# One transposed layout for both graph layers, and one visit to the matrix where both can be served

## The chip, the cores and the metric

The kernel runs on one core of one Trainium2 chip. The metric is device time in microseconds. Three runs of the kernel before are given, and one profiled execution of it, from which all rows below are taken.

## What is computed

`x` is 8192 x 64 and `adj` is 8192 x 8192, both float32, so `adj` is 268 MB and stays in device memory. `adj` has few non-zero entries, but it is stored and read densely. Two residual layers follow one another, each ending in a layer norm over the 64 features. Cut to what matters:

```python
# layer 0
Ax = adj @ x
x  = layernorm(x + 1.0 - 0.1 * x - 0.01 * sum(x * Ax, axis=1))          # called h from here on
# layer 1, A = adj without its diagonal, d = diag(adj)
node_support = concat[(A > 0) @ h, (A < 0) @ h]
edge_output  = gru(node_support, h, edge weights)
hw  = h @ W
att = softmax over columns of where(A > 0, e_plus, where(A < 0, e_minus, -9e15))
edge_support = (att * A) @ hw           # e_plus, e_minus: one number per row, from (A > 0) @ hw and (A < 0) @ hw
node_output  = gru(edge_support, h, node weights)
out = layernorm(h + d * edge_output + d * node_output)
```

Layer 1 needs `h` of all 8192 rows for any one of its rows, and a row of `h` needs its whole row of `adj`. Since the logit of an entry depends on its row and its sign alone, the softmax needs for each row only the sums `A @ h`, `(A > 0) @ h` and the number of positive entries. Both kernels take the matrix to have no negative entries off the diagonal; they count signs as they go, and at the end a flag starts a second, complete sweep for both signs if that was wrong.

## The kernel before, in words

Each engine (PE multiplies matrices, DVE, ACT and POOL work elementwise, SP issues loads) has its own instruction list, in order; semaphores couple them. `layer0` and `layer1` are two stages, and each reads the whole of `adj` once.

**Layer 0** (`layer0`) goes through `adj` by rows: 64 tiles of 128 rows (four groups `g` of 32 rows, taken 2048 rows apart, on partitions 32g to 32g+31), each in four strips of 2048 columns. SP loads a strip by four DMAs of 256 KB, one for each group (`load`, L214 to L218), into `ring`, which holds eight strips. PE makes the matching piece of `x @ x.T` (L398, L399, x split into a high and a low part), DVE multiplies it by the strip and adds up each row (L466), ACT takes the signs and adds them up (L342). After every eight tiles `norm` turns the sums into h, ACT makes the rounded half of h (`split_h`) and stores h to a scratch tensor `h_rows` in device memory through its own queue (L314).

**Layer 1** (`Sweep` with `signs=1`) goes through `adj` by 16 blocks `k` of 512 rows, each in eight units `u`. A unit is 512 rows by four groups of 256 columns; SP loads it by four DMAs of 512 KB (`load_unit`, L120), of 1 KB runs, into a quarter of the same `ring`, in the order g = 0, 1, 2, 3. POOL clears the diagonal in every unit that holds a piece of it and multiplies by one elsewhere (L672). DVE transposes 32 x 32 squares, half a unit at a time, into `at` (L711), so that columns of `adj` lie on partitions. ACT makes a 0/1 `mask` (L941) and adds it up. PE adds up `A @ h` in float32, two accumulators of 64 partitions that alternate (L1027), and `(A > 0) @ h` with h as two rounded parts (L1038). Beside the products of block k runs a chain of small steps for block k-1 (`weave` puts each at a fixed half-unit): evacuation, counts, softmax, two GRU cells, layer norm, store. The chain reads h back from `h_rows` twice, by `staged_rows` and `rows`, through ACT's queue.

The order of loads is the order of SP's list; nothing else issues loads of `adj`. A load waits until the part of `ring` that it overwrites has been consumed (`gram_free` and `s_sign` in layer 0, `turned` in layer 1).

```python
for u in range(U):                                  # Sweep.sync, layer 1
    sp.wait_ge(s["turned"], k * (2 * U) + 2 * (u + 1 - slots))
    load_unit(sp, b, prefix, k, u)
```

Of the kernel before, what the change touches and what calls it, by code (L numbers as in the profile page):

```python
# [5 lines left out]
P = 128  # L6
Q = 32
G = P // Q
# [15 lines left out]


def carry(eng, s_carry):


    eng.sem_inc(s_carry, 1)
# [3 lines left out]

# [10 lines left out]

def build_gnn(nc, x, adj, w_gat, a_gat, w_ih_e, w_hh_e, b_ih_e, b_hh_e, w_ih_n, w_hh_n, b_ih_n, b_hh_n, out):
    N = adj.shape[0]
    GQ = N // G
    C = GQ // Q
    NB = N // P
    assert N % 2048 == 0 and x.shape[1] == D  # L50


    STRIP = 4 * BANK
    SPT = N // STRIP
    RING = 8
    TPB = RING // SPT
    LNG = min(8, C)
    BODIES = LNG // TPB
    GROUPS = C // LNG
    XG = C // 4  # L60


    K = N // BANK
    UC = 8
    U = C // UC
    SLOTS = min(4, U)
    HC = UC // 2
    H = 2 * U
    RB = BANK // Q


    scratch = nc.dram_tensor("h_rows", (Q, G * C, D + 1), F32, kind="Internal").ap()
    stack = ExitStack()

    def sem(name):
        return stack.enter_context(nc.semaphore(name))

    def keep(name, shape, dt):
        return stack.enter_context(nc.sbuf_tensor(name, shape, dt))

    with stack:

        h = keep("h", [P, C, D + 1], F32)
        parts = keep("parts", [P, C, 2, D], F32R)
        ones = keep("ones", [P, P], F32R)
        one = keep("one", [P, 1], F32)
        ring = keep("ring", [P, RING, STRIP], F32)
        ident = keep("ident", [P, P], F32)  # L90
        flag = keep("flag", [1, 1], I32)
        wT = keep("wT", [D, 2, D], F32)
        a12 = keep("a12", [D, 2], F32)
        wie = keep("wie", [P, 2, 3, D], F32)
        whh = keep("whh", [D, 3, 2 * D], F32)
        w2 = keep("w2", [P, 3, D], F32)

        w_edge = keep("w_edge", [P, 2, D], F32)
        w_node = keep("w_node", [P, 2, D], F32)
        va = keep("va", [P, 2, 2], F32)  # L100
        pick = keep("pick", [P, 1], F32)
        two = keep("two", [P, D], F32)
        dnat = keep("dnat", [P, NB], F32)
        bias = keep("bias", [P, 2, 3], F32)
        brz = keep("brz", [P, 2], F32)
        bhn = keep("bhn", [P, 1], F32)
        not_diag = keep("not_diag", [P, K * U // 2, Q], F32)
        power = keep("power", [P, LNG], F32)

        s_carry = sem("carries_waits")  # L110
        s_nd = sem("not_diag_made")
        s_scr = sem("h_stored")
        s_raw = {prefix: [sem(f"{prefix}unit_loaded{i}") for i in range(SLOTS)] for prefix in ("f_", "g_")}

        v = dict(locals())
        layer0(nc, v)
        layer1(nc, v)


def load_unit(sp, v, prefix, k, u):  # L120

    RB, UC, GQ, slot = v["RB"], v["UC"], v["GQ"], u % v["SLOTS"]
    raw = unit_view(v, slot).rearrange("p (f m) -> p f m", f=RB)
    for g in range(G):
        sp.dma_start(
            raw[Q * g:Q * g + Q, :, :],
            v["adj"][bass.ds(k * BANK, BANK), GQ * g + UC * Q * u:GQ * g + UC * Q * (u + 1)].rearrange(
                "(f ii) m -> ii f m", ii=Q)).then_inc(v["s_raw"][prefix][slot], 16)


def unit_view(v, slot):

    return v["ring"][:, 2 * slot:2 * slot + 2, :].rearrange("p r m -> p (r m)")


def layer0(nc, v):


    (N, GQ, C, STRIP, SPT, RING, TPB, LNG, BODIES, GROUPS, XG) = (
        v[k] for k in "N GQ C STRIP SPT RING TPB LNG BODIES GROUPS XG".split())  # L140
    (x, adj, h, parts, ones, one, ring, ident, wT, a12, wie, whh, w2, va, pick, bias, brz, bhn,
     power, sem, scratch, two, dnat, s_carry) = (
        v[k] for k in ("x adj h parts ones one ring ident wT a12 wie whh w2 va pick bias brz bhn "
                       "power sem scratch two dnat s_carry").split())

    with ExitStack() as ctx:
        def sb(name, shape, dt):
            return ctx.enter_context(nc.sbuf_tensor(name, shape, dt))

        high2 = sb("high2", [P, N], F32R)
        low2 = sb("low2", [P, N], F32R)
        pair = sb("pair", [P, 2, P], F32R)

        weighed = sb("weighed", [P, STRIP], F32)
        wstage = weighed[:, :].rearrange("p (a d) -> p a d", d=D)
        signs = sb("signs", [P, STRIP], BF16)
        outer = sb("outer", [P, C, SPT], F32)
        rowsign = sb("rowsign", [P, C, SPT], F32)  # L160
        wihn = sb("wihn", [D, 3, D], F32)
        lsum = sb("lsum", [P, 4, LNG], F32)
        sq = weighed[:, 0:LNG * D].rearrange("p (c d) -> p c d", d=D)
        ps = ctx.enter_context(nc.psum_tensor("ps", [P, 2, 4, BANK], F32))
# [307 lines left out]


def layer1(nc, v):

# [654 lines left out]
```

## Time and profile before

| | us |
|---|---|
| three runs | 2596.84, 2608.81, 2649.73 (median 2608.81) |
| span of the profiled execution | 2620.7 |
| PE busy (matmul) | 1694.2 (65%) |
| DVE busy | 1422.8 (54%) |
| ACT busy | 1170.0 (45%) |
| POOL busy | 126.7 (5%) |
| read from device memory | 543.59 MB |

The span runs from the first to the last instruction of the slowest (here the only) core, and lies 0.5% above the median of the runs. "Busy" is the share of the span in which at least one instruction of the engine was at work. An engine that is not the bottleneck may idle freely, so the table alone does not say what sets the time.

### The profile page before, as it was taken

To read this page: it belongs to the slowest core of one execution; us is meant where nothing else is said; L and a number is where in the kernel's file an instruction comes from. 1 tells how busy PE (TensorE), PEld (TensorE's weight loads), DVE (VectorE), ACT (ScalarE), POOL (GpSimd) and SP (SyncE) were. 2 spreads that over 40 slices of the span, in tenths; PEclk is the share of its full clock that TensorE was granted. 3 is DMA by queue.
4 is the path that set the end of the run, shared out by engine and by line. 5 is a ranking of instruction groups with operands and counts; after the bars stand their busy time and mean duration, and the time that the engine had idled before them with its cause. 6 is when DMAs were issued, how large, how long until landed. Compare 5 with 4: busy or idle time off the path is not lost. (4 is left out here: it accounts for less than half of the span.)

```text
span 2620.7 us, 26888 instructions
## 1 busy us (share of the span) xinstructions
PE 1694.2 (65%) x6262; PEld 888.5 (34%) x6262; DVE 1422.8 (54%) x1465; ACT 1170.0 (45%) x1351; POOL 126.7 (5%) x171
## 2 busy tenths in 40 slices
PE   6546554545546545544677787777777787777775
PEld 5334333334334433333222232323332332332332
DVE  4445554545555454545445555565556655655654
ACT  4444444444435444443344444444444444444442
POOL 0000000000000000000000000000000000000000
PEclk8778777777778777777788898889889898889887
DMA  9999999999999999999999999999999999999992
GB/s 187 220 223 225 225 229 226 229 225 229 221 222 226 221 225 220 224 221 215 200 198 204 206 204 205 203 202 205 206 205 207 208 205 206 206 206 208 207 210 52
DMA packets 367091, 548.14 MB, mean 209 GB/s; under 512 B 71136, under 2 KB 333280, under 8 KB 334304
## 3 DMA queue, kind: packets, MB, share of 16 engines
q1 hardware_dynamic: 336144, 539.10, 105.1%
q10 hardware_dynamic: 30928, 8.83, 2.2%
q8 instruction: 7, 0.11, 0.0%
q14 instruction: 12, 0.10, 0.0%
HBM read 543.59 MB, written 4.23 MB: 209 GB/s over the span
## 5 line engine op out<-in xcount | busy, mean ns | idle before, releaser
L466 DVE SCALAR_TENSOR_TENSOR weighed<-ring,ps 128x2048 f32<-128x2048 f32 x256 | 585.7, 2288 | 555.9 <-PE ps L399 287.8
L711 DVE STREAM_TRANSPOSE at<-ring 128x2048 f32<-128x2048 f32 x256 | 579.9, 2295 | 559.1 <-POOL ring L672 547.1
L398 PE MATMUL ps<-high,pair 128*128 128x512 f32 x1024 | 498.6, 487 | 557.0 <-ACT pair L325 496.0
L1027 PE MATMUL ps<-at,h 128*64 128x512 f32 x2048 | 599.5, 708 | 324.0 <-DVE at L711 250.5
L941 ACT ACTIVATE mask<-at 128x2048 fp32r<-128x2048 uint32 x256 | 489.3, 1911 | 694.0 <-DVE at L711 687.1
L342 ACT ACTIVATE signs<-ring 128x2048 bf16<-128x2048 f32 x256 | 489.1, 1911 | 551.4 <-DMA ring<-in_adj 544.9
L398 PEld LDWEIGHTS ps<-high,pair 128*128 128x128 f32 x1024 | 238.7, 233 | 690.0 <-DVE weighed L466 501.9
L399 PE MATMUL ps<-low,pair 128*128 128x512 f32 x1024 | 468.2, 457 | 0.0
L1027 PEld LDWEIGHTS ps<-at,h 128*64 128x64 f32 x2048 | 146.3, 153 | 593.5 <-DVE at L711 368.7
L1038 PE MATMUL ps<-mask,parts 128*128 128x512 f32 x1024 | 333.4, 451 | 8.0 <-ACT mask L941 7.9
L1038 PEld LDWEIGHTS ps<-mask,parts 128*128 128x128 f32 x1024 | 190.5, 207 | 291.1 <-issue 179.4
L399 PEld LDWEIGHTS ps<-low,pair 128*128 128x128 f32 x1024 | 237.9, 232 | 50.3
L672 POOL TENSOR_TENSOR ring<-ring,not_diag 128x256 f32<-128x256 f32 x128 | 93.1, 728 | 1228.5 <-DMA ring<-in_adj 1207.9
L264 POOL TENSOR_TENSOR lsum<-lsum,power 128x8 f32<-128x8 f32 x8 | 13.1, 1639 | 1220.1 <-DVE lsum L449 1220.1
L342 ACT ACTIVATION_READ_ACCUMULATOR signs<-ring x256 | 47.7, 186 | 0.0
L941 ACT ACTIVATION_READ_ACCUMULATOR mask<-at (+1 forms) x256 | 47.7, 186 | 0.0
L325 ACT CAST pair<-high 64x128 fp32r x64 | 19.1, 298 | 39.1 <-ACT signs L342 24.0
L1085 PE MATMUL ps<-sums,w_edge 128*64 128x512 f32 x64 | 35.5, 636 | 0.0
L1088 PE MATMUL ps<-wsum,w_node 128*64 128x512 f32 x64 | 35.5, 636 | 0.0
L313 ACT CAST parts<-h x8 | 4.9, 618 | 65.2 <-DVE h L451 65.2
L1073 PE MATMUL ps<-ident,prob 128*64 128x128 f32 x128 | 18.4, 289 | 11.8 <-DVE prob L811 11.7
L968 ACT ACTIVATE tr<-ps,brz 128x512 f32<-128x512 f32 x16 | 11.0, 687 | 24.9 <-PE ps L1088 24.9
(132 smaller groups left out, 656.2 us busy)
## 6 DMA issues: line engine op xcount, KB each, us to landing
ring<-in_adj SPq DMA_DIRECT2D x1024, 256.0 KB, 31.3
ring<-in_adj SPq DMA_DIRECT2D x512, 512.0 KB, 13.1
h_rows<-h ACTq DMA_DIRECT2D x32, 65.0 KB, 8.9
stage<-h_rows ACTq DMA_DIRECT2D x64, 32.5 KB, 8.5
h<-in_x SPq DMA_DIRECT2D x16, 128.0 KB, 5.7
nat<-h_rows ACTq DMA_DIRECT2D x64, 32.0 KB, 8.2
out<-yo ACTq DMA_DIRECT2D x16, 128.0 KB, 10.0
weighed<-in_L_gnn_w_ih_e ACTq DMA_DIRECT2D x4, 48.0 KB, 3.7
```

The source lines that it names most:

```text
L325: nc.scalar.copy(pair[half, t % 2, :].rearrange("p (g q) -> p g q", g=G), src[half, :].bitcast(F32).rearrange("p (g m) -> p g m", g=G)[:, ...
L342: nc.scalar.activation(signs[:, :], ring[:, slot, :], ACT.Sign, accum_out=rowsign[:, :, :].rearrange("p c s -> p (c s)")[:, bass.ds(unit, ...
L398: nc.tensor.matmul(o, pair[:, t % 2, :], high2[:, cols], start=True, stop=False)
L399: last = nc.tensor.matmul(o, pair[:, t % 2, :], low2[:, cols], start=False, stop=True)
L466: nc.vector.scalar_tensor_tensor(out=weighed[:, :], in0=ring[:, slot, :], scalar=1.0, in1=ps[:, slot % 2, :, :].rearrange("p b n -> p (b n ...
L672: nc.gpsimd.tensor_tensor(out=diag, in0=diag, in1=b["not_diag"][:, bass.ds(k * (U // 2) + u // 2, 1), :].to_broadcast([P, UC, Q]), op=ALU. ...
L711: nc.vector.transpose(b["at"][:, slot, :, :].rearrange("p c (f q) -> p f c q", q=Q), raw[:, :, HC * part:HC * part + HC, :]).then_inc(s["t ...
L941: nc.scalar.activation(b["mask"][:, half % 2, :, :].rearrange("p c i -> p (c i)"), b["at"][:, half % 4, :, :].rearrange("p c i -> p (c i)" ...
L1027: last = mm(o, h[:, c, 1:], b["at"][:, slot, cl, :], start=c < 2, stop=c >= H * HC - 2)
L1038: last = mm(ps[:, 3 * i + ACC_S, :], parts[:, c, :], b["mask"][:, mslot, cl, :], **ends)
L1085: mm(ps[lo, bank, :], b["w_edge"][:, t, :], sums[:, 0, :], start=True, stop=signs == 1)
L1088: mm(ps[hi, bank, :], b["w_node"][:, t, :], wsum[:, 0, :], start=True, stop=True, skip_group_check=True).then_inc(s["gates"], 1)
```

## The change

Both stages now use one layout, the transposed one. The unit is 512 rows (block `k`) by a window `w` of 2048 columns, 4 MB; group g of 32 partitions takes 512 neighbouring columns, in runs of 2 KB. `ring` holds three units. A unit is worked off in four steps of 128 x 2048 elements. DVE transposes a step in place, in `ring`; PE and ACT read it there, as runs of 32 elements.

There are three kinds of unit. `Plan` writes the order out:

- a first pass over k = 0 to 15: (k, w) with w >= k // 4 is FIRST: it serves layer 0 only, since h of its columns is not known yet. With w < k // 4 it is BOTH: h of window w is known already (four blocks of layer 0 make a window), and one visit adds up `A @ x` and `A @ h` by one matmul with 128 stationary columns (x and h side by side in `xh`), and the masked sum as well. Layer 1's partial sums of blocks 4 to 15 go to device memory (`partial`).
- a second pass over the units that were FIRST, as SECOND, for layer 1; the partial sums come back and are added on POOL (`add_saved`).

Four units of each of the 16 blocks are visited in the first pass (40 FIRST, 24 BOTH) and 40 in the second: 104 units of 4.19 MB, in 416 steps, where before two whole readings are 128 times 4.19 MB. Layer 0's `x @ x.T` (L398, L399) and DVE's weighing of whole strips (L466) are gone; layer 0 takes `A @ x`, multiplies by the transposed x once per block (`weigh`) and adds up by 20 one-column matmuls (`outer_sums`). The count of positive entries is now made by PE (bfloat16 matmuls of 32 stationary columns, `masked`). In a BOTH step ACT makes two sign passes, the mask and the sum of signs. `h_rows` and its stores and reloads are gone from the normal path: h stays in SBUF and is copied out of `xh` (`rows_of_h`). The diagonal is cleared on POOL in the 16 SECOND units that hold it. Loads are split: SP issues groups 0 and 1, ACT groups 2 and 3. POOL's queue takes the weights, rows of x, the partial sums and the output. There are no loops any more: every engine's list is written out. The sweep for both signs stays behind the flag.

The core of the diff:

```diff
+            kinds = [(FIRST, w) for w in range(k // 4, W)] + [(BOTH, w) for w in range(k // 4)]
...
+            block = self.block(len(self.chains), number, k, [(SECOND, w) for w in range(k // 4, W)])
+            block.chain = at = max(block.end + 2, at + 10)
...
+def load_groups(eng, v, unit, groups):
+
+    for g in groups:
+        eng.dma_start(
+            v["ring"][Q * g:Q * g + Q, unit.region, :, :],
+            v["adj"][BANK * unit.k:BANK * unit.k + BANK,
+                     WIN * unit.w + BANK * g:WIN * unit.w + BANK * g + BANK].rearrange("(f i) m -> i f m", i=Q)
+        ).then_inc(v["s_ld"][unit.region], 16)
...
+def half_free(v, eng, unit):
+
+    last = v["plan"].units[unit.u - REGIONS].end
+    eng.wait_ge(v["s_products"], last + 1)
+    eng.wait_ge(v["s_masks"], last + 1)
...
+def sync_program(sp, v):
...
+    for unit in plan.units[REGIONS:]:
+        half_free(v, sp, unit)
+        load_groups(sp, v, unit, (0, 1))
...
+    def add_saved(block):
+        b = saved_before(plan, block)
+        pool.wait_ge(v["s_saved_loaded"][b % 2], 16 * (b // 2 + 1))
+        pool.wait_ge(v["s_lows"], 2 * (block.i + 1))
+        gp.tensor_tensor(out=v["lows"][:, :], in0=v["lows"][:, :], in1=v["sav"][:, b % 2, :],
+                         op=ALU.add).then_inc(v["s_lows_summed"], 1)
...
+def scalar_program(act, v):
...
+    for u in range(REGIONS):
+        if u < plan.W:
+            load_x(act, v, u, (2, 3))
+        load_groups(act, v, plan.units[u], (2, 3))
...
+        act.wait_ge(v["s_turned"], n + 1)
+        if n >= 2:
+            act.wait_ge(v["s_masked"], n - 1)
+        if step.kind == FIRST:
+            sc.activation(v["signs"][n % 2][:, :, :].rearrange(chunked, i=Q), at, ACT.Sign,
+                          accum_out=v["sign_sum"][:, column:column + 1]).then_inc(v["s_masks"], 1)
+        else:
+            sc.activation(v["mask"][:, n % 2, :, :].rearrange(chunked, i=Q), at.bitcast(U32), ACT.Sign,
+                          accum_out=v["seen"][:, column:column + 1]).then_inc(v["s_masks"], 1)
+        if step.kind == BOTH:
+            earlier = plan.both_until(n - 1)
+            if earlier:
+                act.wait_ge(v["s_scanned"], earlier)
+            sc.activation(v["junk"][:, :].rearrange("p (f c i) -> p f c i", f=RB, i=Q), at, ACT.Sign,
+                          accum_out=v["sign_sum"][:, column:column + 1]).then_inc(v["s_scanned"], 1)
...
+    for n in range(plan.tail):
+        if n < plan.total:
+            scan(plan.steps[n])
+        unit = plan.by_unit_end.get(n - 2)
+        if unit and unit.u + REGIONS < len(plan.units):
+            half_free(v, act, plan.units[unit.u + REGIONS])
+            load_groups(act, v, plan.units[unit.u + REGIONS], (2, 3))
...
+    def products(step):
...
+        pe.wait_ge(v["s_turned"], n + 1)
...
+        for i in range(CPS):
+            c, rhs = CPW * step.w + CPS * step.m + i, columns(step, i)
+            if step.kind == BOTH and not (step.opens_masked and i == 0):
+                last = mm(ps[:, bank, :], both[:, c, :], rhs, start=False, stop=end and i == CPS - 1,
+                          skip_group_check=True)
+            elif step.kind == BOTH:
+                mm(ps[LO, bank, :], xh[:, c, 0, :], rhs, start=False, stop=False, skip_group_check=True)
+                last = mm(ps[HI, bank, :], xh[:, c, 1, :], rhs, start=True, stop=False, skip_group_check=True)
+            elif step.kind == FIRST:
+                o = ps[LO, bank, :] if i % 2 == 0 else ps[HI, other, :]
+                last = mm(o, xh[:, c, 0, :], rhs, start=step.opens and i < 2, stop=end and i >= CPS - 2,
+                          skip_group_check=True)
+            else:
+                o = ps[LO, bank, :] if i % 2 == 0 else ps[HI, bank, :]
+                last = mm(o, xh[:, c, 1, :], rhs, start=step.opens and i < 2, stop=end and i >= CPS - 2,
+                          skip_group_check=True)
+        last.then_inc(v["s_products"], 1)
...
+    def masked(step):
...
+        pe.wait_ge(v["s_masks"], n + 1)
+        if step.kind != FIRST:
...
+            for i in range(CPS):
+                c = CPW * step.w + CPS * step.m + i
+                last = mm(ps[:, bank, :], parts[:, c, :], v["mask"][:, n % 2, i, :],
+                          start=step.opens_masked and i == 0, stop=end and i == CPS - 1, skip_group_check=True)
...
+            for i in range(CPS):
+                marks = v["signs"][n % 2][:, i, :]
+                if step.kind == BOTH:
+                    marks = v["mask"][:, n % 2, i, :].bitcast(BF16)[:, 1::2]
+                last = mm(ps[Q * i:Q * i + Q, COUNTS, :], v["ones32"][:, :], marks, start=step.opens, stop=end,
+                          skip_group_check=True, tile_position=(0, Q * i))
...
+    for n in range(plan.tail):
+        if n < plan.total:
+            products(plan.steps[n])
+        if 1 <= n <= plan.total:
+            masked(plan.steps[n - 1])
...
+    def turn(step):
+        unit = step.unit
+        if step.m == 0:
+            loaded(v, dve, unit)
+            if unit.diagonal:
+                dve.wait_ge(v["s_diagonal_out"], plan.diagonals.index(unit) + 1)
+        square = v["ring"][:, unit.region, :, CPS * Q * step.m:CPS * Q * (step.m + 1)].rearrange(
+            "p f (c q) -> p f c q", q=Q)
+        ve.transpose(square, square).then_inc(v["s_turned"], 1)
```

## Rows read from the trace of the kernel before

**Rows 1.** By stretch: length, busy PE, PEld, DVE, ACT, POOL; granted clock, DMA share, GB/s.

```profile
0.00:1206.00 1206.00, 648.80 (x2285) 468.21 (x2286) 625.13 (x603) 556.03 (x663) 16.39 (x26) 0.78 1.03 222
...
1280.00:2560.00 1280.00, 980.57 (x3748) 389.32 (x3748) 731.42 (x772) 572.02 (x639) 102.31 (x136) 0.88 1.15 205
2560.00:2621.00 61.00, 36.19 (x134) 16.33 (x130) 29.00 (x59) 16.47 (x22) 3.44 (x4) 0.70 0.21 40
```

**Rows 2.** Page: packets, and DMA issues (line, queue, count, KB, us to landing).

```profile
DMA packets 367091, 548.14 MB, mean 209 GB/s; under 512 B 71136, under 2 KB 333280, under 8 KB 334304
...
ring<-in_adj SPq DMA_DIRECT2D x1024, 256.0 KB, 31.3
ring<-in_adj SPq DMA_DIRECT2D x512, 512.0 KB, 13.1
...
weighed<-in_L_gnn_W_gat ACTq DMA_DIRECT2D x1, 16.0 KB, 3.1
```

**Rows 3.** What SP's queue waited for: us in total, times, longest.

```profile
SPq L29 <- DVE weighed L466: 573.2, 213, 15.2
...
SPq L125 <- DVE at L711: 6.4, 2, 5.5
```

**Rows 4.** Line 125, layer 1's loads: issue time, ns, min/median/max.

```profile
L125 SPq DMA_DIRECT2D ring<-in_adj x512: 311/2389/12438, 1205.7 to 2560.4; - x171
```

**Rows 5.** DMA queues from 930 to 941 us: packets, MB, share of 16 engines.

```profile
q1 hardware_dynamic: 444, 2.41, 102.4%
```

**Rows 6.** The same from 942 to 947 us, while h rows are stored.

```profile
q1 hardware_dynamic: 198, 1.07, 76.4%
q10 hardware_dynamic: 184, 0.27, 26.3%
```

**Rows 7.** By stretch, columns as in rows 1: two moments of layer 1, both while ACT's queue loads rows of h.

```profile
1339.20:1341.20 2.00, 2.00 (x12) 0.98 (x12) 0.84 (x1) 0.42 (x2) 0.74 (x1) 1.00 1.19 186
...
1416.20:1418.20 2.00, 0.00 (x0) 0.00 (x0) 1.81 (x3) 0.71 (x1) 0.00 (x0) 1.00 1.16 268
```

**Rows 8.** Groups by line and form: busy us, mean ns | idle before, releasers.

```profile
L1027 PE MATMUL ps<-at,h 128*64 128x512 f32 x2048 | 599.5, 708 | 324.0 <-DVE at L711 250.5 <-DVE wsum L737 72.6
...
L711 DVE STREAM_TRANSPOSE at<-ring 128x2048 f32<-128x2048 f32 x256 | 579.9, 2295 | 559.1 <-POOL ring L672 547.1 <-PE ps L1027 6.2 <-DVE pcount L750 2.9
...
L941 ACT ACTIVATE mask<-at 128x2048 fp32r<-128x2048 uint32 x256 | 489.3, 1911 | 694.0 <-DVE at L711 687.1 <-PE ps L1038 6.9
...
L1038 PE MATMUL ps<-mask,parts 128*128 128x512 f32 x1024 | 333.4, 451 | 8.0 <-ACT mask L941 7.9
...
L941 ACT ACTIVATION_READ_ACCUMULATOR mask<-at x240 | 44.7, 186 | 0.0
...
L1061 PE MATMUL ps<-va,sums 64*128 64x1 f32 x128 | 17.6, 256 | 2.0 <-DVE sums L744 2.0
...
L824 DVE TENSOR_TENSOR wsum<-ps,wsum 64x512 f32<-64x512 f32 x16 | 11.1, 695 | 2.5 <-PE ps L1073 2.1
...
L411 DVE TENSOR_TENSOR low<-ps,high 128x512 f32 x16 | 10.8, 690 | 13.8 <-ACT high L285 13.8
```

**Rows 9.** Order of time on PE from 1800 us: start, length, what.

```profile
1802.17 1.20 PE L1038 MATMUL ps<-mask,parts 128*128 128x512 f32 x4 [0.18 <-ACT mask L941]
1803.30 1.94 PE L1027 MATMUL ps<-at,h 128*64 128x512 f32 x8
1805.17 1.20 PE L1038 MATMUL ps<-mask,parts 128*128 128x512 f32 x4
```

**Rows 10.** The same at 2527 us, after PE had idled.

```profile
2527.84 3.68 PE L1027 MATMUL ps<-at,h 128*64 128x512 f32 x8 [3.16 <-DVE at L711]
```

**Rows 11.** Order of time at the start, SP's queue: the loads of x.

```profile
0.80 12.41 SPq L210 DMA_DIRECT2D h<-in_x  x16
```

**Rows 12.** Order of time at the end: last big products, last instruction.

```profile
2583.99 1.20 PE L1038 MATMUL ps<-mask,parts 128*128 128x512 f32 x4
...
2614.32 0.14 DVE L597 CAST flag<-miss 1x1 int32<-1x1 f32 x1
```

More of the change, by code:

```diff
@@ L23 @@
 AX = mybir.AxisListType.X
-def carry(eng, s_carry):
-    eng.sem_inc(s_carry, 1)
+WIN = 2048
+RB = BANK // Q
+CPW = WIN // P
+STEPS = 4
+CPS = CPW // STEPS
+REGIONS = 3
+LO, HI = slice(0, D), slice(D, P)
+FIRST, BOTH, SECOND = "first", "both", "second"
+MASKED, COUNTS, SMALL, TURN = 4, 5, 6, 7
+GATE_R, GATE_IN, GATE_HN, STATE = 4, 5, 6, 7
 class Chain:
@@ L42, in after, with __init__ @@
         self.eng.wait_ge(self.sem, self.base + self.n)
+class Step:
+    def __init__(self, n, unit, kind, k, w, m, block):
+        self.n, self.unit, self.kind, self.k, self.w, self.m, self.block = n, unit, kind, k, w, m, block
+        self.opens = self.opens_masked = False
+class Unit:
+    def __init__(self, u, kind, k, w, block, first):
+        self.u, self.kind, self.k, self.w, self.block, self.first = u, kind, k, w, block, first
+        self.end = first + STEPS - 1
+        self.region = u % REGIONS
+        self.diagonal = kind == SECOND and w == k // 4
@@ new lines, with __init__, block, both_until @@
+class Block:
+    def __init__(self, i, number, k, first, end):
+        self.i, self.number, self.k, self.first, self.end = i, number, k, first, end
+class Plan:
+    def __init__(self, N):
+        self.N, self.W, self.K, self.C = N, N // WIN, N // BANK, N // P
+        W, K = self.W, self.K
+        self.steps, self.units, self.visit, self.chains = [], [], [], []
+        number = 0
+        for k in range(K):
+            kinds = [(FIRST, w) for w in range(k // 4, W)] + [(BOTH, w) for w in range(k // 4)]
+            self.visit.append(self.block(len(self.visit), number, k, kinds))
+            number += 1
+        self.first_steps = len(self.steps)
+        order = []
+        for a, b in ((0, W - 1), (1, W - 2)):
+            if a < b:
+                order += [4 * x + j for j in range(4) for x in (a, b)]
+        order += [k for k in range(K) if k not in order]
+        at = 0
+        for k in order:
+            block = self.block(len(self.chains), number, k, [(SECOND, w) for w in range(k // 4, W)])
+            block.chain = at = max(block.end + 2, at + 10)
+            self.chains.append(block)
+            number += 1
+        self.total = len(self.steps)
+        self.tail = at + 16
+        self.by_chain = {b.chain: b for b in self.chains}
+        self.by_end = {b.end: b for b in self.visit}
+        self.by_first = {b.first: b for b in self.visit}
+        self.by_unit_end = {u.end: u for u in self.units}
+        self.diagonals = [u for u in self.units if u.diagonal]
+        self.saved = [b for b in self.visit if b.k >= 4]
+    def block(self, i, number, k, kinds):
+        block = Block(i, number, k, len(self.steps), len(self.steps) + STEPS * len(kinds) - 1)
+        masked = False
+        for kind, w in kinds:
+            unit = Unit(len(self.units), kind, k, w, block, len(self.steps))
+            self.units.append(unit)
+            for m in range(STEPS):
+                step = Step(len(self.steps), unit, kind, k, w, m, block)
+                step.opens = step.n == block.first
+                if kind != FIRST and not masked:
+                    step.opens_masked = masked = True
+                self.steps.append(step)
+        return block
+    def both_until(self, n):
+        return sum(s.kind == BOTH for s in self.steps[:n + 1])
@@ L81, in build_gnn @@
-    with stack:
[L85 to L117, printed above, removed]
@@ L551, in layer1 @@
+                vector_program(dve, v)
+        full = Sweep(nc, v)
+        flag = v["flag"]
         with nc.Block() as block:
```

1482 lines of the change are left out of this document (909 added, 573 removed).

## The prediction, made before the change was built

> **What bounds the kernel now.** I began with the stretches of the span [rows 1]. The core moves 222 GB/s through layer 0 and 205 GB/s through layer 1, with a DMA share of 1.03 and 1.15; PE is busy for 54% of layer 0 and 77% of layer 1, and no other engine for more. So loading sets the pace in both. What SP waited for says how [rows 3]: in layer 0 it waited 573.2 us for DVE to free strips and refilled each at once, with a load landing 31.3 us after its issue [rows 2], so the ring was always queued full. In layer 1 it waited only 6.4 us for a free place; there each issue took 2389 ns (median) although the shortest took 311 [rows 4]: SP was held in the issue itself by a full queue. An engine that gets faster gains nothing; fewer bytes, or more bytes per microsecond, do.
>
> Is it the 16 DMA engines that are full? Compare 930 to 941 us, where SP's queue q1 alone moves 2.41 MB in 11 us (219 GB/s) for a share of 102.4% [rows 5], with 942 to 947 us, where ACT's queue q10 stores h beside it [rows 6]: q1 still moves 1.07 MB in 5 us (214 GB/s), but for a share of 76.4%, and the total is 268 GB/s. A quarter of the engines' time had been waiting in the path of the loads. In layer 1 there are moments with a second stream of loads, reads of h rows on ACT's queue, and they differ: 186 GB/s at 1339 us, 268 at 1416 [rows 7]. Both streams go through the partition groups 0 to 3 in turn; I read the two values as the streams meeting in one half of the partitions, or being in different halves. That reading is an inference.
>
> **The change, part by part.**
>
> *Bytes.* 104 units in place of 128: 436.2 MB for 536.9. With x read twice, the output and the partial sums out and back (2.1 + 2.1 + 2.1 + 3.1 + 3.1 MB) 448.8 MB in place of 548.1 [rows 2]. The h rows that go (160 DMAs) were part of those.
>
> *Rate.* SP now loads groups 0 and 1 (partitions 0 to 63), ACT groups 2 and 3 (64 to 127), at the same time, in runs of 2 KB, between the 8 KB and 1 KB of before. If the two streams hinder each other, the rate lies between 205 and 222, say 213 GB/s. If they run in different halves, the nearest row is 268, with a small second stream of 256-byte rows that itself is slow; two equal streams of 2 KB runs should do better, and I take 300, bounds 268 and 390 (390 would be a little under twice 205). At 300 a step of 1.05 MB takes 3.5 us, at 213 4.9.
>
> The Trainium skill, page "SBUF — State Buffer", sections "Door 1: The DMA port swizzle" and "Can I just issue two DMAs to hit both halves?", says that partitions 0 to 63 reach only 8 of 16 ports, some 218 GB/s (the rate of rows 1 and 5 agrees), but also that two concurrent DMAs on the two halves gained only 6% over one. By 6% the rate would be about 226 GB/s and the time some 2010 us. Rows 6 and 7 at 268 speak against that limit.
>
> *PE.* In layer 1 a half-unit runs 1.13 us of masked and 1.87 us of float32 products from start to start [rows 9], 3.0 together, at the high clock; each float32 pair of 64 columns overlaps (2048 records of 708 ns are busy for 599.5 us [rows 8]). A SECOND step is that: 3.0. A FIRST step has the 1.87 and four count matmuls of 32 columns; no row shows these. They cost 0.25 if they run side by side as the 64-column ones do, 1.13 if one after another as the masked ones: 2.1 to 3.0, I take 2.5. A BOTH step has four float32 matmuls of 128 columns, which have no partner to overlap with: twice 1.87 less a hand-over, 3.6; with 1.13 masked and the counts, 5.0 to 5.8, I take 5.4. Small work in the first pass, per block: 20 one-column matmuls, two records each, of 0.14 (17.6 us over 128 [rows 8]), 5.5, and turning x: 7. In the second pass the chain stays about what it was: L1027 and L1038 are busy for 932.9 us [rows 8] in the 1380 from the first load of layer 1 [rows 4] to the last big product [rows 12], so some 865 in the stretch of 1280, where PE is busy for 980.57 [rows 1]; 115 are left, 7 a block, 8 with gaps. Layer 0's x @ x.T goes, from cover of the loads: worth nothing by itself.
>
> *Reading in place.* PE now streams runs of 32 elements, 2 KB apart. No row shows that on PE; DVE reads and writes such runs at the cost of plain ones (L411, 690 ns, beside L824, 695 [rows 8]). I take 0; the upper bound, half speed, is a rival below.
>
> *DVE and ACT.* A transpose takes 2.3 us, a sign pass 1.91 + 0.19 [rows 8]. DVE has 2.3 a step and, as in layer 1, some 11 us a block of chain (731 us less the transposes in 1280 us): under PE in every kind of step but FIRST, where they are level and loading is slower. ACT has 2.1, in a BOTH step 4.2, under PE's 5.4.
>
> *Moved steps and new waits.* ACT issues half of the loads. An issue that finds room takes 0.31 to 0.78 us (L210: 16 in 12.41 [rows 11]); two a unit are under 1.6 us in four steps, within ACT's slack. The wait `half_free` stands before them: if it is late, the next scan is queued behind it, and PE's masked products behind that; it is placed two steps after the unit it asks about, so I cost it at 0 while PE lags less than two steps. In the opening ACT stands before 14 DMAs, and a queue took some five of 512 runs (13.1 us to landing at 2.4 an issue [rows 2, 4]), so the first scans wait for about 9 MB: I add 20 us for x (12.4 at the rate of rows 11) and this. PE's masked products of step n stand behind the products of step n+1, so at a unit's end they wait for the next load; nothing but the next-but-one scan waits for them. On POOL the clearing of the diagonal, now for 16 units, waits for its load with `add_saved`, `widen`, the roots and the stores queued behind; in the second pass the chain has ten steps (35 us) for a block, which covers this. POOL's clearing before every diagonal unit of layer 1 stood between load and transpose but inside the load time: 0. Written-out lists must be fetched: no row prices it. It is 0 if fetching runs ahead, and 140 us if PE stood still 45 times (a guess) for the 3.1 us in which 16 KB landed [rows 2]; I take 25.
>
> *Sum, against the profiled span of 2620.7.* Opening 20. Blocks 0 to 3, all FIRST, 64 steps at 3.5 (loads): 224. Blocks 4 to 15: PE needs 96 x 2.5 + 96 x 5.4 + 12 x 7 = 842, loads 192 x 3.5 = 672: PE is late, 842. Second pass: PE 160 x 3.0 + 16 x 8 = 608, loads 560 and 42 for the small transfers = 602: level, 608. The end: the last chain after its last big product took 29 us [rows 12]; 30. Together 1724. Not all PE time is at the high clock: layer 1 was granted 0.88 [rows 1], and a burst after idling ran its 1.94 us in 3.68 [rows 10]. PE idles less now; at 0.95, half-way, the 842 + 608 grow by 76. With the 25 for fetching: 1825 us of span. The median of the runs is 0.9955 of the span, hence **1817 us**.
>
> What is late next is PE, no longer the loads: with loads for nothing the sum would fall only by blocks 0 to 3, some 50 us.
>
> **The rivals.** *(A) Two queues load no faster than one.* For it: the 186 of rows 7; ACT issues its half later than SP, so that the halves may follow one another. Against: rows 6 and the 268. Then 448.8 MB at 213 are 2107, with 30 for the end 2137 of span, and blocks 12 to 15 do not change this (PE 82 a block, loads 79): 2130 us. By the skill's 6% it would be the 2010 above. *(B) Engines hand over badly*: FIRST and SECOND steps near balance on three engines in strict order, BOTH at 5.8, the clock at 0.88, fetches at their bound: 1724 + 48 + 38 + 200 (1450 / 0.88) + 140, about 2150 at worst, 1950 in the middle. *(C) PE streams the strided runs at half speed*: 1.87 more in a FIRST and a SECOND step, 3.6 in a BOTH: 598 + 346, hence 2760, slower than before; it decides from a factor of about 1.8. Only DVE's rows speak against it. *(D) The flag goes up* and the second sweep runs: above 3000, since layer 1 took 1400 for one sign; the counts now come from other sums, but by exact integers.
>
> **How the numbers follow.** Forecast (loads beside each other, PE the bound) 0.65; A 0.20; B 0.10; C 0.04; D 0.01. The likeliest case's own range, with the bounds of the counts (76 down, 86 up), the rate (268: +90; 390: -50) and the clock (-76, +100), is 1690 to 1960. The range takes in A: 1700 to 2140. Faster by over 2% (about what a measurement of this kernel can tell from no change) are all but C, D and a bit of B: 0.93; within 2%: 0.02; slower 0.05.
>
> **What would show it.** Right: GB/s of 260 or more in the first 250 us; BOTH stretches with PE busy over 0.9, at a clock near 1 and GB/s falling there; DMA share clearly under 1 late in the first pass. A: GB/s flat at 205 to 225 and PE waiting for DVE, DVE for loads, throughout. C: float32 records much over 708 ns at full clock. B: no engine over 0.8 busy and no load late. The prediction is wrong if the first pass from block 4 on does not take about 59, 70 and 82 us a block in its three parts.

## The result, and the profile after

The changed kernel takes 1910.99 us (median of 4 runs, 1904.16 to 1923.95); the kernel before took 2625.81 us beside it. The ratio is 0.7324, 95% interval 0.7248 to 0.7401: faster by 27%. The forecast was 1817 us, 94 us too low; the measured time lies inside its range.

The page of the changed kernel: span, busy time, and from the 40 equal slices the granted clock and the rate, then the two queues that load.

```profile
span 1913.9 us, 18654 instructions
...
PE 1601.3 (84%) x7182; PEld 650.9 (34%) x7182; DVE 1176.2 (61%) x1039; ACT 1157.1 (60%) x1307; POOL 119.3 (6%) x157
...
PEclk9998899999999999999999999988888888888885
...
GB/s 282 236 320 316 321 338 264 295 294 277 269 230 273 251 244 269 242 218 250 248 219 242 237 287 251 221 217 209 207 211 213 201 224 202 225 200 226 172 9 7
DMA packets 240269, 450.46 MB, mean 235 GB/s; under 512 B 24496, under 2 KB 24512, under 8 KB 240176
...
q1 hardware_dynamic: 122256, 219.20, 48.6%
q10 hardware_dynamic: 114048, 219.17, 47.5%
```

Where 222 and 205 GB/s were the pace of whole layers [rows 1], the third to the sixth slice now move 316 to 338. Then the rate falls step by step to some 210, and the clock with it in the last third. I cut the span where VectorE turns the first step of a new stage: the opening ends at 24 us, FIRST blocks 0 to 3 at 256, blocks 4 to 15 at 1050; the second pass ends where its last turn is done, at 1843. By stretch, columns as in rows 1:

```profile
24.00:256.00 232.00, 170.13 (x948) 51.30 (x948) 146.48 (x73) 134.98 (x149) 3.06 (x4) 0.91 1.04 303
256.00:1050.00 794.00, 734.99 (x3342) 306.54 (x3339) 478.49 (x269) 584.34 (x616) 23.55 (x25) 0.97 1.06 259
1050.00:1843.00 793.00, 658.98 (x2749) 273.55 (x2749) 524.74 (x615) 425.79 (x523) 71.95 (x80) 0.90 0.98 212
1843.00:1914.00 71.00, 35.30 (x134) 17.87 (x130) 25.64 (x79) 12.01 (x22) 8.01 (x10) 0.60 0.04 10
```

Set beside the terms of the prediction (its 76 us for the clock shared out by length, 44 and 32):

| stretch | predicted | measured |
|---|---|---|
| opening and blocks 0 to 3 | 20 + 224 | 256 |
| blocks 4 to 15 | 842 + 44 | 794 |
| second pass | 608 + 32 | 793 |
| end | 30 | 71 |
| fetching instructions | 25 | no stretch of its own |
| span | 1825 | 1914 |

The first pass came out 80 us under its two terms, the second pass and the end 194 over. That the total misses by only 5% is partly luck: these two errors have opposite signs. So the question is the second pass: PE is busy for only 659 of 793 us there, while the DMA engines show a share of 0.98 at 212 GB/s, the rate of one queue before the change. That looks like loading. The experiments say that it isn't.

The two readings I started from, both in the trace. **Theory 1, turn-taking.** The loads of one unit come from two queues, and ACT issues its half later than SP. Here SP's half was issued at 1561.66, ACT's at 1567.03; from 1568.5 to 1571.5 us SP's queue alone moves data although both are waiting. At 133 us both move, and the sum is 360 (issue rows from the order of time; then the DMA queues of the two moments).

```profile
1561.66 0.99 SPq L294 DMA_DIRECT2D ring<-in_adj  x2
...
1567.03 0.86 ACTq L294 DMA_DIRECT2D ring<-in_adj  x2
```

```profile
DMA packets 300, 0.61 MB, mean 204 GB/s; under 512 B 1, under 2 KB 1, under 8 KB 300
...
q1 hardware_dynamic: 300, 0.61, 105.8%
```

```profile
DMA packets 1630, 3.24 MB, mean 360 GB/s; under 512 B 46, under 2 KB 46, under 8 KB 1630
...
q1 hardware_dynamic: 816, 1.64, 53.1%
q10 hardware_dynamic: 814, 1.61, 52.5%
```

**Theory 2, hand-overs.** One round of the second pass, where the row norm of one block (L1066 to L1079) and the softmax of the next (L1000 to L1011) stand in the same step of VectorE's list. VectorE first, then TensorE (start, length, what, and in brackets how long the engine had been idle and who ended it):

```profile
1533.29 4.49 DVE L910 STREAM_TRANSPOSE ring<-ring 128x2048 f32<-128x2048 f32 x2
1543.01 0.42 DVE L1066 TENSOR_TENSOR y<-ps,dnat 128x256 f32<-128x256 f32 x1 [5.23 <-PE ps L848]
...
1547.75 0.16 DVE L1011 TENSOR_SCALAR co<-pcount 128x4 f32<-128x4 f32 x1
1547.95 2.31 DVE L910 STREAM_TRANSPOSE ring<-ring 128x2048 f32<-128x2048 f32 x1
```

```profile
1535.63 3.68 PE L724 MATMUL ps<-ring,xh 128*64 128x512 f32 x8 [4.74 <-DVE ring L910]
...
1541.86 1.10 PE L848 MATMUL ps<-two,state 128*128 128x64 f32 x8
1542.90 1.94 PE L724 MATMUL ps<-ring,xh 128*64 128x512 f32 x8
1544.77 1.20 PE L741 MATMUL ps<-mask,parts 128*128 128x512 f32 x4
1550.31 3.42 PE L724 MATMUL ps<-ring,xh 128*64 128x512 f32 x8 [4.35 <-DVE ring L910]
```

Read it in order. VectorE is idle for 5.23 us, waiting for TensorE's L848, though the next turn is ready to be done (the last load of its unit had landed at 1526); it stands behind in the list. Then it works off both pieces for 4.9 us, and only then turns the next step, 2.31 us. TensorE has meanwhile run out of turned steps, idles for 4.35 us, and its next eight records take 3.42 us where they took 1.94 a step earlier: it comes back at the lower of its two clock levels (1.2 GHz in place of 2.4; the granted clock from 1550.3 to 1553.7 is 0.55), as it did in rows 10. There are two such idle stretches to a block's chain; in the second pass 27 of them last 4.3 to 5.4 us, 124 us together.

One more view of the same trace speaks for Theory 2 before any experiment: what VectorE's turns waited for in the second pass (L910, 1050 to 1843). Of loads it has one row, us and times:

```profile
  DMA ring<-in_adj: 1.3, 1
```

In blocks 4 to 15 the same row has 148.4 us. In the second pass the loads are simply there when VectorE comes to them, although the DMA engines are busy all the time.

### The profile page after: what moved, and what is told of

The parts are those of the page before. It is cut to its first block, busy times and chain, and to the rows that moved or that the text cites. A ratio compares the mean times of both kernels' runs of the same rounds, so it can differ in the third digit from the quotient of the medians.

```text
span 1913.9 us, 18654 instructions
## 1 busy us (share of the span) xinstructions
PE 1601.3 (84%) x7182; PEld 650.9 (34%) x7182; DVE 1176.2 (61%) x1039; ACT 1157.1 (60%) x1307; POOL 119.3 (6%) x157
## 2 busy tenths in 40 slices
DMA packets 240269, 450.46 MB, mean 235 GB/s; under 512 B 24496, under 2 KB 24512, under 8 KB 240176
## 4 chain that ended last, share of the span: by engine, by line
PE 56%; DVE 16%; DMA 15%; ACT 5%; issue 4%; ACTq 3%; POOL 1%; DVEq 0%
PE ps L713 18%; DMA ring<-in_adj 15%; PE ps L724 11%; PE ps L741 11%; DVE ring L910 8%; PE ps L720 5%; PE ps L752 3%; ACTq L303 2%; ACT mask L521 1%; ACTq L294 1%; ACT xn L567 1%; PE ps L823 1%; PE ps L848 1%; PE ps L797 1%; PE ps L816 1%
## 5 line engine op out<-in xcount | busy, mean ns | idle before, releaser
L910 DVE STREAM_TRANSPOSE ring<-ring 128x2048 f32<-128x2048 f32 x416 | 931.5, 2284 | 257.8 <-DMA ring<-in_adj 236.7
L521 ACT ACTIVATE mask<-ring 128x2048 fp32r<-128x2048 uint32 x256 | 489.1, 1911 | 404.5 <-PE ps L741 163.0
L724 PE MATMUL ps<-ring,xh 128*64 128x512 f32 x1280 | 361.1, 682 | 134.0 <-DVE ring L910 134.0
L720 PE MATMUL ps<-ring,xh 128*64 128x512 f32 x1280 | 341.2, 658 | 77.9 <-DVE ring L910 75.7
L518 ACT ACTIVATE signs<-ring 128x2048 bf16<-128x2048 f32 x160 | 305.8, 1911 | 153.0 <-DVE ring L910 94.4
L713 PE MATMUL ps<-ring,xh 128*128 128x512 f32 x744 | 352.5, 617 | 0.0
L724 PEld LDWEIGHTS ps<-ring,xh 128*64 128x64 f32 x1280 | 91.5, 149 | 302.2 <-DVE ring L910 160.1
L713 PEld LDWEIGHTS ps<-ring,xh 128*128 128x128 f32 x744 | 136.3, 193 | 167.2 <-issue 165.6
L527 ACT ACTIVATE junk<-ring 128x2048 bf16<-128x2048 f32 x96 | 181.8, 1894 | 0.0
L720 PEld LDWEIGHTS ps<-ring,xh 128*64 128x64 f32 x1280 | 83.3, 145 | 220.6 <-issue 125.8
L752 PE MATMUL ps<-signs,ones 128*32 128x512 bf16 x640 | 66.2, 404 | 0.0
L1066 DVE TENSOR_TENSOR y<-ps,dnat 128x256 f32<-128x256 f32 x16 | 6.8, 425 | 82.7 <-PE ps L848 82.7
L521 ACT ACTIVATION_READ_ACCUMULATOR mask<-ring 128x1 f32 x256 | 47.7, 186 | 0.0
L1052 DVE TENSOR_TENSOR xh<-ps,xh 128x512 f32<-128x512 f32 x16 | 11.1, 692 | 59.5 <-ACT xh L606 59.5
```

The costliest lines, as they stand in the source:

```text
L518: sc.activation(v["signs"][n % 2][:, :, :].rearrange(chunked, i=Q), at, ACT.Sign, accum_out=v["sign_sum"][:, column:column + 1]).then_inc( ...
L521: sc.activation(v["mask"][:, n % 2, :, :].rearrange(chunked, i=Q), at.bitcast(U32), ACT.Sign, accum_out=v["seen"][:, column:column + 1]).t ...
L527: sc.activation(v["junk"][:, :].rearrange("p (f c i) -> p f c i", f=RB, i=Q), at, ACT.Sign, accum_out=v["sign_sum"][:, column:column + 1]) ...
L713: last = mm(ps[:, bank, :], both[:, c, :], rhs, start=False, stop=end and i == CPS - 1, skip_group_check=True)
L720: last = mm(o, xh[:, c, 0, :], rhs, start=step.opens and i < 2, stop=end and i >= CPS - 2, skip_group_check=True)
L724: last = mm(o, xh[:, c, 1, :], rhs, start=step.opens and i < 2, stop=end and i >= CPS - 2, skip_group_check=True)
```

## The experiments

All times are medians of 4 runs beside the kernel before (2 runs for the one with a quarter of the loads); 1911 is the changed kernel.

### ACT's half issued early

```diff
     for n in range(plan.tail):
+        unit = plan.by_unit_end.get(n - 1)
+        if unit and unit.u + REGIONS < len(plan.units):
+            half_free(v, act, plan.units[unit.u + REGIONS])
+            load_groups(act, v, plan.units[unit.u + REGIONS], (2, 3))
         if n < plan.total:
             scan(plan.steps[n])
-        unit = plan.by_unit_end.get(n - 2)
-        if unit and unit.u + REGIONS < len(plan.units):
-            half_free(v, act, plan.units[unit.u + REGIONS])
-            load_groups(act, v, plan.units[unit.u + REGIONS], (2, 3))
```

> ACT issues its half of a unit's load ahead of the scan of the next unit's first step, not behind the scan of its second; nothing else is moved. Theory 1 (turn-taking: the half that is issued first keeps the transfer engines to itself at about 210 GB/s, and the two halves run together at 330 to 370 only where both are pending when the engines come free): the stretches with one queue alone nearly go, and the second pass falls from 795 us to the work of TensorE in it, 640 to 670, so the time from 1911 to 1750 to 1790. Theory 2 (the hand-overs of the finishing steps and TensorE's clock set the second pass, and the loads only follow): 1880 to 1920, with the loads running together and then idle.

Measured 1838.71 us, ratio 0.6975 (0.692 to 0.703): between the two. By stretch (blocks 0 to 3, blocks 4 to 15, second pass):

```profile
24.00:224.00 200.00, 161.70 (x952) 49.68 (x952) 146.72 (x73) 134.06 (x149) 3.06 (x4) 0.96 1.05 348
224.00:964.00 740.00, 709.48 (x3309) 298.57 (x3308) 476.31 (x269) 575.06 (x608) 23.80 (x25) 0.99 0.85 278
964.00:1764.00 800.00, 665.69 (x2781) 277.19 (x2781) 525.51 (x615) 434.10 (x531) 71.76 (x79) 0.90 0.65 211
```

Theory 1 holds in the first pass, which ends 86 us earlier, with 348 GB/s in blocks 0 to 3. In the second pass it falls: the DMA engines now have a share of 0.65, so the loads are done before they are needed (no turn there waited for one), and the stretch is as long as before, 800 us for 793. A stretch that stays when its loads stop pressing was not set by them; a full DMA share was the loads following at whatever pace they were asked for.

### SP's half issued late

```diff
         half_free(v, sp, unit)
+        sp.wait_ge(v["s_turned"], min(plan.units[unit.u - REGIONS].end + 3, plan.total))
         load_groups(sp, v, unit, (0, 1))
```

> SP's half waits until the turn that ACT's half waits for anyway, so that both are issued within about 1 us, at the later of the two places. Theory 1 (turn-taking): the halves run together at 330 to 370 GB/s although one of them starts later than in the changed kernel; second pass 650 to 720, time 1770 to 1840. Theory 2 (hand-overs and clock): 1900 to 1930. A third reading (ACT's half is merely late, whatever SP does): a later SP makes it worse, 1930 to 2000.

Measured 1910.23 us, ratio 0.7253 (0.7194 to 0.7313): Theory 2's number, and below the 1930 to 2000 of the third reading, but this run tells less than I wanted. The halves were not issued together; in the first pass ACT's came 2.3 us behind SP's (median; 6.0 in the changed kernel), since ACT reaches its place later than the turn allows:

```profile
533.07 0.84 SPq L294 DMA_DIRECT2D ring<-in_adj  x2
...
536.97 0.86 ACTq L294 DMA_DIRECT2D ring<-in_adj  x2
```

With the early issue of the run before, the two rows were 0.01 us apart (133.75 and 133.76). In the second pass the lag fell to 1.0 us (median; 5.4 in the changed kernel) and the DMA share to 0.81, and the stretch stayed at 789 us: one more sign that loads do not set it.

### Other groups, and one queue

In the first, SP loads groups 0 and 2, ACT 1 and 3: `(0, 1)` becomes `(0, 2)` and `(2, 3)` becomes `(1, 3)` at all calls of `load_groups`, and at those of `load_x` for the first three windows. In the second SP loads `(0, 1, 2, 3)` of `adj`, and ACT's calls of `load_groups` are gone.

> SP loads groups 0 and 2 of each unit, ACT groups 1 and 3, at the places of the changed kernel: while both queues run they write the same half of the partitions. If two queues are all that the rate needs: 1890 to 1930 as the changed kernel, with moments at 330 to 370 GB/s. If it is the two halves of the partitions: no moment much over 220 GB/s, 104 units of 4.19 MB at 210, about 2080 to 2160.

> SP issues all four groups of each unit, ACT none after the weights. If one queue works its list in order, one group of 32 partitions at a time: 205 to 215 GB/s throughout, 104 units of 4.19 MB, 2080 to 2160. If the second queue brought nothing but the place of the issue: 1900 or less, since SP's issue is never late.

The swap took 2017.76 us (median; 1986 to 2045, the profiled run 2011.59): neither number. The DMA queues at 161 to 163 us and at 166 to 167.2 us:

```profile
DMA packets 214, 0.42 MB, mean 212 GB/s; under 512 B 7, under 2 KB 7, under 8 KB 214
...
q10 hardware_dynamic: 106, 0.22, 54.3%
q1 hardware_dynamic: 108, 0.21, 52.8%
```

```profile
DMA packets 213, 0.43 MB, mean 358 GB/s; under 512 B 3, under 2 KB 3, under 8 KB 213
...
q1 hardware_dynamic: 106, 0.22, 52.7%
q10 hardware_dynamic: 107, 0.21, 51.9%
```

Both queues carry equal bytes in both moments, so their number can't explain 212 against 358. The order of groups can. A group of a unit is 512 packets of 2 KB; counted off in the order of each queue's list, SP is in group 0 and ACT in group 1 at 161 to 163 us, so both write partitions 0 to 63, and at 166 to 167 SP is in group 2 and ACT still in group 1, in different halves. Counted so over the whole run, in pieces of 1 us in which each queue has at least 30% of the packets, the median is 213 GB/s in the same half (104 pieces) and 315 in different halves (329). My number failed because I took the queues to stay in the same half throughout. One queue took 2205.70 us (ratio 0.8349, 0.828 to 0.8418) at 207 to 215 GB/s, above the 2080 to 2160 expected; its opening of 32 us and its end of 70, which I had left out, are the excess. So two streams pay only where they write different halves of the partitions, as the prediction read rows 7.

And in both runs the time is lost in the first pass alone. Their second passes, the swap and then the one queue:

```profile
1151.00:1939.00 788.00, 648.23 (x2723) 268.65 (x2724) 524.54 (x615) 419.12 (x515) 71.75 (x79) 0.90 0.96 211
```

```profile
1330.00:2134.00 804.00, 652.42 (x2708) 268.63 (x2708) 521.95 (x615) 415.45 (x511) 71.68 (x79) 0.90 1.02 207
```

With one queue, with two in step and with two in turn, VectorE's list being the same, this stretch takes 788 to 804 us, while the first pass runs from 964 us (its end with the early issue) to 1330.

### Turns ahead of the finishing pieces

```diff
-    for n in range(plan.tail):
-        if n < plan.total:
-            turn(plan.steps[n])
+    for n in range(1):
+        turn(plan.steps[n])
+    for n in range(plan.tail):
+        if n + 1 < plan.total:
+            turn(plan.steps[n + 1])
```

> VectorE turns step n+1 ahead of the finishing pieces of step n, not behind them; the loads are issued as in the changed kernel. Theory A (VectorE's order sets the second pass: its turn stands behind pieces that wait for TensorE, TensorE then waits for the turn and comes back at half clock): the 102.4 us for two blocks go to 80 to 85, if the loads can follow. With the halves still taking turns at 210 GB/s the second pass's 160 steps of 1.05 MB need 799 us, as much as now: 1870 to 1910. If the halves come to overlap by themselves: 1770 to 1800. Theory B (TensorE's own work at its granted clock, or the length of the finishing chain, sets 102.4): periods unchanged, 1900 to 1920.

> The same order on VectorE, and ACT's half issued early as in the run before. Theory A: the second pass goes from 800 to 640 to 670, the rows of 3.4 to 3.7 us for eight records after an idle stretch nearly go, and the time is 1680 to 1710. Theory B: 1830 to 1845 as with the early issue alone.

> As the kernel with both edits, but a unit of the second pass loads only a quarter of its rows (the rest of its place keeps old data, and the flag is held down), so the second pass has a quarter of the bytes. If loads still hold back the kernel with both edits, this is faster by what they cost, 20 to 60 us; if the engines alone set the second pass, the two are within 15 us of each other, 1680 to 1710.

The order alone, with the loads issued as in the changed kernel, gives 1746.44 us, ratio 0.6649 (0.6585 to 0.6713); with ACT's early issue 1673.33, ratio 0.6369 (0.631 to 0.6427); with a quarter of the second pass's loads 1672.55. The second pass in the three:

```profile
1029.00:1672.00 643.00, 608.45 (x2731) 258.15 (x2729) 522.44 (x610) 417.49 (x515) 71.28 (x79) 0.98 1.03 261
```

```profile
957.00:1600.00 643.00, 612.50 (x2762) 261.28 (x2760) 519.18 (x610) 424.76 (x523) 70.97 (x78) 0.99 0.80 263
```

```profile
942.00:1597.00 655.00, 624.46 (x2789) 267.22 (x2789) 518.82 (x610) 430.88 (x529) 70.57 (x78) 0.98 0.28 71
```

Theory A holds, and 1746 is below even its lowest case: 793 us become 643, and of the 150 us some 50 are TensorE's own work done at a better clock (659 to 608 us busy; 0.90 to 0.98 granted), the rest is waiting. I was wrong about the loads: once TensorE asked for them steadily, the halves overlapped of themselves (261 GB/s, share 1.03), so turn-taking is not a ceiling but what the queues fall into. ACT's half still came 5.1 us behind SP's there (median), so equal places of issue aren't needed for an overlap either. And loads at 71 GB/s leave the total where it was, within 1 us (the stretch reads longer because its first load, a quarter as long, lets VectorE begin it 15 us sooner; it ends 3 us sooner): with both edits the engines alone set the second pass, PE at 95%.

### Chains nine steps apart

One number of `Plan`: `max(block.end + 2, at + 10)` becomes `max(block.end + 2, at + 9)`. In the first run nothing else; in the second with both edits above. A chain can't start before its block is done, so by `Plan` the starts come 9 and 11 steps apart in turn over much of the pass, not 9 throughout; row norm and softmax are in neighbouring steps either way, and the last chain starts 3 steps after its unit.

> The finishing chains start 9 steps apart in place of 10, nothing else. In the changed kernel the row norm of one block and the softmax of the next stand in the same step of VectorE's list; at 9 they stand in neighbouring steps. If their meeting makes the stall: second pass shorter by 40 to 80 us, and the end shorter by 10 to 20 since the last chain starts 3 steps after its unit in place of 8: 1830 to 1860. If any turn behind a waiting piece stalls: second pass within 20 us of 795, only the end shorter: 1885 to 1910.

> Both edits and the chains 9 steps apart. If the 70 us of the end come from the lag that a spacing of 10 leaves (the last chain starts 8 steps after the last unit, and 23 steps of lists are left): end 45 to 55, time 1645 to 1660. If the end is the serial length of one chain: 1668 to 1678. If closer chains press on VectorE in the second pass: 1680 to 1700.

1802.12 us, ratio 0.6821 (0.6759 to 0.6883), better than the better case. By stretch, second pass and end:

```profile
1051.00:1751.00 700.00, 629.13 (x2768) 265.78 (x2766) 524.08 (x639) 423.41 (x522) 74.58 (x83) 0.96 1.02 240
1751.00:1804.00 53.00, 26.85 (x108) 14.23 (x106) 19.95 (x55) 11.97 (x21) 5.27 (x6) 0.66 0.03 6
```

So 93 of the 150 us go when the pieces no longer meet; the idle stretches of 4.3 us and more are gone, the longest left is 3.8. That it is row norm and softmax alone isn't shown, since other pieces of neighbouring chains moved apart as well. The other 57 us went only with the new order of turns. With both edits, 1643.22 us, ratio 0.6218 (0.6161 to 0.6276), 2 us below its first case and the fastest version here. Its end shrinks as in the run above:

```profile
1593.00:1644.00 51.00, 24.52 (x94) 12.23 (x89) 19.96 (x55) 10.38 (x19) 5.27 (x6) 0.65 0.03 7
```

### Without the merged visits

All units FIRST and then SECOND: `kinds = [(FIRST, w) for w in range(W)]`, the second pass over `range(W)`, and no saved partial sums.

> The changed kernel without its merged visits: all 64 units are read twice, as FIRST and as SECOND, 128 units in place of 104, and no partial sums go out and back; both queues as in the changed kernel. If the merged visit saves time by the loads and turns that it saves: 16 first blocks at the 52 us of blocks 1 to 3 and 16 second blocks at some 70 (16 steps of 3.05, 8 of the finishing chain, 13 of stalls), 2030 to 2090. If it saves none, since TensorE needs as much for a FIRST and a SECOND step (1.9 and 3.0) as for a BOTH step (4.9): 1900 to 1930.

> The same on the kernel with both edits (early issue by ACT, turns ahead on VectorE). If loads set the pace of FIRST steps: 16 first blocks at 46 us (370 GB/s), 16 second ones at 58 to 60, with opening and end 1750 to 1810. If TensorE sets everything: 1670 to 1695, level with 1673.

On the changed kernel 1977.18 us, ratio 0.7507 (0.7431 to 0.7584), 66 us slower than with merged visits; on the one with both edits 1727.13, ratio 0.655 (0.6485 to 0.6614), 54 us slower. Both lie between my two cases. First and second pass of the latter:

```profile
24.00:789.00 765.00, 653.27 (x3924) 202.00 (x3924) 618.05 (x331) 529.84 (x560) 20.29 (x18) 0.94 1.05 358
789.00:1672.00 883.00, 872.01 (x3890) 366.18 (x3890) 737.94 (x740) 606.91 (x706) 53.85 (x60) 1.00 0.89 300
```

1648 us for the two in place of 207 + 726 + 643 = 1576, so 72 more. Of these, 38 are TensorE's busy time (1525 us in place of 158 + 716 + 613 = 1487) and 34 its idle time: FIRST steps must wait for their loads, 765 us at 358 GB/s with PE busy for 653. So a merged visit saves about as much in products as it hides of layer 0's loads. The total grows by less than 72 because the end is 23 us shorter: every block now has 16 steps in the second pass, and the last chain starts 2 steps after its unit. Beside the version with chains nine steps apart, where that lag is small too, the difference is 84 us (1727 against 1643). At 24 of 64 units the merged visits are worth 54 to 66 us out of the 715 gained; the rate is worth 295 (one queue, 2206, against 1911), nearly all of it in the first pass.

## Why the prediction came out as it did

**Right: what bounded the kernel, and in the main the rate.** That loads set the pace before was not tested on that kernel itself; the nearest run, one queue for 450 MB in place of 548 (0.82 of the bytes), came out at 0.835 of its time. With two halves loaded together, blocks 0 to 3 ran at 303 GB/s (300 taken). That it is so near is luck: in 165 of these 232 us both queues move a fair share, at a median of 356 GB/s, and in the other 67 one of them or both have little, at some 220 or less; with the early issue the stretch has 348. The sum of 448.8 MB stands against 450.46. The page "SBUF — State Buffer" of the Trainium skill, in "Door 1: The DMA port swizzle", gives one half of the partitions 8 of the 16 ports; 207 to 215 GB/s with one queue and 212 with two in one half agree. Its section "Can I just issue two DMAs to hit both halves?" says no, with 6% gained; here the trace doesn't agree: 358 to 360 GB/s in different halves, against 204 to 212. By that rule the prediction had 2010 us; the run is at 1911, and 2206 with one queue.

**Right: reading in place costs nothing.** Eight float32 records of 64 columns take 1.94 us over runs of 32 elements, as at 1542.90 above, and took 1.94 before [rows 9]. Rival C is out, and so is D: nothing of the second sweep ran.

**Right in kind, too large: TensorE in the first pass.** Predicted 59, 70 and 82 us a block for blocks 4 to 7, 8 to 11 and 12 to 15; measured 238, 265 and 291 us for four blocks each, so 59.5, 66 and 73. In the last of these PE is busy for 287 of 291 us:

```profile
759.00:1050.00 291.00, 286.96 (x1198) 131.21 (x1195) 159.70 (x90) 229.68 (x242) 7.70 (x8) 0.99 1.06 236
```

A BOTH step there, products, masked, counts and the next products:

```profile
962.37 3.70 PE L713 MATMUL ps<-ring,xh 128*128 128x512 f32 x8
965.50 1.49 PE L741 MATMUL ps<-mask,parts 128*128 128x512 f32 x4
966.92 0.41 PE L752 MATMUL ps<-mask,ones 128*32 128x512 bf16 x4
967.26 3.70 PE L713 MATMUL ps<-ring,xh 128*128 128x512 f32 x8
```

From start to start it is 3.13 + 1.42 + 0.34 = 4.9, where the prediction had 3.6 + 1.13 + 0.63, 5.4. So the products of 128 columns, which were said to have no partner to overlap with, do overlap (eight records of 592 ns take 3.70 us, and the next kind starts 0.57 us before they end), the masked ones come out dearer, and the four count matmuls (0.41 us for four records of some 404 ns) run side by side, near the low bound of 0.25. Twelve such steps to a block make up some 6 of the 9 us between 82 and 73.

**The signs.** Over 260 GB/s in the first 250 us: yes, 303. BOTH stretches with PE busy over 0.9, near full clock, and GB/s falling: busy 203 of 238, 245 of 265 and 287 of 291 us at a granted 0.94, 0.95 and 0.99, with 289, 256 and 236 GB/s, so in the later two. A DMA share clearly under 1 late in the first pass: no, it was 1.06 in the last part. With ACT's half issued early it is 0.73 in the same four blocks, which take 286 us there: the share was no measure of need, as in the second pass.

**Wrong: the second pass.** The step that failed is "Second pass: PE 160 x 3.0 + 16 x 8 = 608", and in it the words on VectorE, "under PE in every kind of step but FIRST". TensorE's work was right: 608 to 612 us busy once its waits were taken away. But I had compared averages: 2.3 us a step and 11 us a block on VectorE stay under TensorE's 3.8 a step, and so I called them beside it. Their order isn't beside it: a turn that is due stands behind pieces that wait for TensorE, and TensorE then waits for the turn. That cost 150 us, of which the clock that I had as a separate term of 32 is a consequence. (The range's upper bound for the clock, +100, is also too small by the prediction's own 0.88: 200 less the 76 in the sum is 124.) This is rival B, at 0.10, in one stage alone; the total stayed inside the likeliest case's own range, 1690 to 1960, only because the first pass came out short.

**Wrong, but smaller: ACT's half.** "The wait `half_free` stands before them", and "I cost it at 0 while PE lags less than two steps". I weighed what the wait does to ACT, not what ACT's place does to the load. Without it the first pass is 86 us shorter and the time 72; rival A had named it as a reason. Whether the halves gain by running together or ACT's half only by starting sooner is not separated: the run that should have done it did not issue them together.

**Wrong: the end.** The 29 us of rows 12 are one chain that starts at once. Here a spacing of 10 steps leaves the last chain 8 steps behind its unit, so nearly two chains are still to run, TensorE mostly idle and at a granted 0.60: 71 us; at 9 steps 53. One chain is also longer than the 30 taken: in the first run without merged visits the last one starts 2 steps behind its unit, and the end is still 42 us, at a granted 0.58. The 12 us of the opening and the first blocks over their term are the turn-taking again, since with the early issue these end at 224. For the 25 us of fetching I found no stretch to put them to; no run took it apart.

## What to carry to other kernels

Where engines run written-out lists, don't compare busy shares alone: go through one round of the lists, and ask of each piece that waits what stands behind it and who needs that; the cure here was one line, doing the next step's work before the waiting piece. A full DMA share and a rate at its old ceiling don't prove that loads bind; take loads away, or let them run early, and see whether the stretch shrinks. And when a load is split over two queues, issue both parts at the same moment (worth 72 us here) and into different halves of the partitions.

## What the hardware showed that I had not expected

The two queues are worth as much as the partitions that they write: with both at work all the time, 212 GB/s in one half and 358 in two, switching every few microseconds. And of two queues with work waiting, the one that was issued 5.4 us earlier kept the DMA engines to itself (3 us watched, 204 GB/s, no byte from the other), while halves issued within 0.01 us ran in step. How the engines choose between queues is not shown by these runs.
